# Six-layer local attention: the guard of the l2 norm moves from a maximum on the sums of squares into the multiply that applies the norm

### What does this kernel compute?

```python
DIM, DEPTH, HEADS, DIM_HEAD, WINDOW = 128, 6, 16, 64, 32
def l2norm(t):
    return t / jnp.maximum(jnp.linalg.norm(t, axis=-1, keepdims=True), 1e-12)
def attn_layer(x, Wqkv, qs, ksc, Wo):
    q, k, v = jnp.split(x @ Wqkv, 3, -1)          # each split into 16 heads of 64
    q = l2norm(q) * qs
    k = l2norm(k) * ksc
    q = q * cos * scale + rotate_half(q) * sin * scale
    k = k * cos * inv + rotate_half(k) * sin * inv
    out = local_attention(q, k, v)                # windows of 32, each looks at itself and the one before
    return out @ Wo
for i in range(DEPTH):
    x = attn_layer(shift_tokens(x), Wqkv[i], ...) + x
    x = ffn_layer(shift_tokens(x), ...) + x
```

### What does the change do?

The maximum on the sums of squares and its semaphore are gone. The logarithm now waits for the sum itself and adds a bias of 1e-35, from a tile of 128x1 that GpSimd fills once at the start. The multiply that applies the norm becomes a `scalar_tensor_tensor`, which takes the minimum of the factor and 1e12 and multiplies it by the projection in the bank; the broadcast factor is now its first operand and the bank its second.

```diff
             e.memset(start[:, 128:256], 0.0).then_inc(start_set, 1)
+            e.memset(g.tiny[:, :], 1e-35)
             e.memset(half[:, :], -0.5).then_inc(half_set, 1)
...
                 rn = self.rn[:, n % 2, :]
-                e.wait_ge(*self.ss_max.of(l, n))
-                e.activation(rn, self.ss[:, n % 2, :], ACT.Ln).then_inc(self.log.sem, 1)
+                e.wait_ge(*self.ssum.of(l, n))
+                e.activation(rn, self.ss[:, n % 2, :], ACT.Ln, bias=g.tiny[:, :]).then_inc(self.log.sem, 1)
...
                 e.tensor_reduce(ss, self.sq[:, n % 2, :].rearrange("p (h d) -> p h d", h=8), AX.X, ALU.add).then_inc(self.ssum.sem, 1)
-                e.wait_ge(*self.ssum.of(l, n))
-                e.tensor_scalar(ss, ss, 1e-24, None, ALU.max).then_inc(self.ss_max.sem, 1)
                 yield self.beat(l, PART[n] + B["hat"])
...
-                e.tensor_tensor(hat, self.B[n % 2][:, :].rearrange("p (h d) -> p h d", h=8), bc(self.rn[:, n % 2, :], DH), ALU.mult).then_inc(self.hatted.sem, 1)
+                e.scalar_tensor_tensor(hat, bc(self.rn[:, n % 2, :], DH), 1e12, self.B[n % 2][:, :].rearrange("p (h d) -> p h d", h=8),
+                                       ALU.min, ALU.mult).then_inc(self.hatted.sem, 1)
```

More of the change, by code:

```diff
@@ L163, in shared_tiles @@
     g.ident, g.mean_of, g.centred, g.eps = sb("ident", [128, 128]), sb("mean_of", [128, 128]), sb("centred", [128, 128]), sb("eps", [128, 1])
+    g.tiny = sb("tiny", [128, 1])
     g.x_all, g.y_all = sb("x_all", [128, TOK]), sb("y_all", [128, TOK])
@@ L724, in __init__ @@
                 self.y1, self.xs = sb("y1", [128, T]), sb("xs", [128, T])
-                self.qk, self.squared, self.ssum, self.ss_max = done("qk", PARTS), done("squared", PARTS), done("ssum", PARTS), done("ss_max", PARTS)
+                self.qk, self.squared, self.ssum = done("qk", PARTS), done("squared", PARTS), done("ssum", PARTS)
                 self.log, self.rnorm, self.hatted = done("log", PARTS), done("rnorm", PARTS), done("hatted", PARTS)
```

### Where does the old version spend its time?

The page is one execution under the profiler, slowest core; times in us unless marked ns, Lnnn a source line. Parts: engine busy times, 40 slices in busy tenths (PEclk is TensorE's granted clock), DMA queues, the critical chain, the costliest instruction groups (busy, mean ns, idle before and its releaser), DMA issues. The chain is left out here.

```text
span 905.1 us, 16857 instructions; the slowest of 8 cores (897.9 to 905.1 us)
## 1 busy us (share of the span) xinstructions
PE 751.5 (83%) x6229; PEld 516.9 (57%) x6229; DVE 672.7 (74%) x1360; ACT 546.9 (60%) x1270; POOL 426.3 (47%) x432
## 2 busy tenths in 40 slices
PE   6978999998989888888988898779884878698883
PEld 4844676566646655664566466557674756144461
DVE  4549985998699689959895988235699647889545
ACT  4225866677667776667776787446672637256542
POOL 2616763675467357627672575040898081700000
PEclk9777888799999999999999999869896888589997
DMA  8211100330131014101500110030201001100000
GB/s 242 89 32 42 42 2 1 89 117 1 41 112 55 2 41 125 42 1 42 156 10 2 41 42 2 1 94 0 77 1 24 24 3 52 33 10 2 1 1 12
DMA packets 18594, 38.67 MB, mean 43 GB/s; under 512 B 6216, under 2 KB 12360, under 8 KB 16464
## 3 DMA queue, kind: packets, MB, share of 16 engines
q1 hardware_dynamic: 18512, 37.59, 14.8%
HBM read 24.21 MB, written 0.26 MB: 27 GB/s over the span
## 5 line engine op out<-in xcount | busy, mean ns | idle before, releaser
L1018 POOL TENSOR_TENSOR wb_work<-wb_work,wb_tab 128x256 f32<-128x256 f32 x192 | 171.5, 914 | 115.3 <-DVE wb_work L945 114.8
L761 PE MATMUL bank<-wb_w_qkv,wb_ysh 128*128 128x512 f32 x192 | 112.5, 678 | 0.8 <-DVE wb_work L945 0.3
L1029 POOL TENSOR_TENSOR wb_pr<-wb_pr,wb_den 128x512 f32<-128x512 f32 x48 | 55.9, 1165 | 86.4 <-DVE wb_den L974 86.4
L945 DVE TENSOR_TENSOR wb_work<-bank,wb_rn 128x512 f32<-128x512 f32 x96 | 66.0, 687 | 17.6 <-ACT wb_rn L863 17.5
L937 DVE TENSOR_REDUCE wb_ss<-wb_work 128x8 f32<-128x512 f32 x96 | 65.1, 678 | 17.5 <-ACT wb_work L857 17.5
L767 PE MATMUL bank<-ident,wb_work 128*128 128x128 f32 x384 | 61.9, 288 | 18.6 <-POOL wb_work L1023 10.3
L952 DVE TENSOR_TENSOR wb_work<-wb_work,wb_tab 128x512 f32<-128x512 f32 x96 | 71.9, 749 | 1.7 <-issue 0.2
L767 PEld LDWEIGHTS bank<-ident,wb_work 128*128 128x128 f32 x384 | 44.9, 145 | 48.3 <-POOL wb_work L1023 20.5
L857 ACT ACTIVATE wb_work<-bank 128x512 f32<-128x512 f32 x96 | 56.7, 592 | 24.8 <-PE bank L761 23.9
L780 PE MATMUL bank<-wb_w_qkv,wb_ysh 128*128 128x512 f32 x96 | 56.3, 671 | 15.2 <-DVE wb_ysh L999 9.3
L1023 POOL TENSOR_TENSOR wb_work<-wb_work 128x512 f32<-128x512 f32 x48 | 64.1, 1336 | 9.8 <-DVE wb_work L952 3.8
(11 more groups left out here) (478 smaller groups left out, 1869.9 us busy)
## 6 DMA issues: line engine op xcount, KB each, us to landing
wb_w_qkv<-in_L_ffn_Wqkv SPq DMA_DIRECT2D x6, 1536.0 KB, 9.8
wb_vs<-wb_v SPq DMA_DIRECT2D x12, 768.0 KB, 5.2
wb_w_o<-in_wb_wo SPq DMA_DIRECT2D x6, 512.0 KB, 10.3
wb_w<-in_L_ffn_W SPq DMA_DIRECT2D x6, 341.0 KB, 10.4
wb_vs<-wb_v SPq DMA_DIRECT2D x12, 128.0 KB, 5.3
wb_w<-in_wb_w SPq DMA_DIRECT2D x6, 192.0 KB, 10.4
sk_operands<-sk_PQ SPq DMA_DIRECT2D x2, 512.0 KB, 5.3
wb_scales<-in_wb_scales SPq DMA_DIRECT2D x6, 128.0 KB, 3.3
```

The costliest lines, as they stand in the source:

```text
L761: e.matmul(self.B[n % 2][:, :], self.ysh[:, 128 * t:128 * t + 128], w.w_qkv[:, l % 2, f:f + 512], start=True, stop=True).then_inc(self.qk. ...
L945: e.tensor_tensor(hat, self.B[n % 2][:, :].rearrange("p (h d) -> p h d", h=8), bc(self.rn[:, n % 2, :], DH), ALU.mult).then_inc(self.hatte ...
L1018: a = e.tensor_tensor(rb[:, :, o:o + 32], hat[:, :, s:s + 32], tab[:, l % 2, 2 * j + 1, t:t + 1, o:o + 32].to_broadcast([128, 8, 32]), ALU ...
```

### How fast was the old version?

| | |
|---|---|
| time, median of 2 runs | 908.93 us (902.42 and 915.43) |
| profiled execution: its own time | 906.87 us |
| profiled execution: span of the slowest core (core 3) | 905.1 us |
| spans of the 8 cores | 897.9 to 905.1 us |
| busy PE / PEld / DVE / ACT / POOL | 83% / 57% / 74% / 60% / 47% of the span |
| the maximum (L939), first and last start | 65.1 and 553.5 us |

### What did the forecast say?

VectorE (84% busy) and TensorE (matmuls 89%) were taken to share the limit in the six layers. Of 47 us net off VectorE (52.8 less 5.6), about half, 25 us, was to show, from 908.93 to 884 us, range 864 to 903 us.

### What happened to the run time?

New time over old: 0.984, so faster.

| | before | changed |
|---|---|---|
| median | 903.68 us (6 runs, 902.42 to 915.43) | 889.37 us (7 runs, 886.67 to 908.72) |
| ratio | | 0.984, 95% interval 0.9819 to 0.986 |
| span of the slowest core in the profile | 905.1 us | 891.4 us |

The changed kernel is 1.6% faster, 14.3 us between the medians. The median of before is now that of six runs; the 908.93 us that the prediction started from was that of two.

A forecast was written before the change was run, and what follows sets the result against it.

The forecast's parts named there:

- the change takes 52.8 us off VectorE, 47 us net: On VectorE: 96 maxima of 550 ns go, 52.8 us; the multiply adds 5.6 us, so VectorE loses 47 us net.
- the new multiply costs 58 ns more each, 5.6 us: The multiply applying the norm on VectorE: 745 ns as scalar_tensor_tensor against 687 ns as tensor_tensor, 96 x 58 ns = 5.6 us.
- the logarithm's bias costs nothing: The bias added to the logarithm on ScalarE should cost nothing.
- about half of what VectorE loses shows in the time: Of VectorE's 47 us, 25 us show; VectorE falls to about 74% of the six layers and TensorE then leads.
- each maximum is also a piece of a part's chain: Between the sum and the logarithm, each maximum is also about 0.6 us of a part's chain.
- The way to the other side: The new multiply waits for GpSimd, some 500 ns more each, eating the 47 us: about 915 us; no chance of its own.

The follow-up runs named there:

- the first kernel: Changed kernel plus a 128x8 scratch maximum behind each sum of squares, without a wait for that sum, its result unused: 889.04 us, ratio 0.9823.
- the second: Changed kernel plus a 128x8 scratch maximum behind each sum of squares that also waits for that sum, its result unused: 903.88 us, ratio 1.0001.

### Why was the prediction right, and where its steps missed?

The kernel was forecast at 884 us with a range of 864 to 903 us, and takes 889.37 us: right in direction and inside the range. The likeliest class was missed, though: a gain of over 2% had a chance of 0.68, and the gain is 1.6%, which had 0.27. The forecast gain was 25 us, the measured one 14.3 us. That 884 us came within 6 us of the result is partly luck: the gain was taken off 908.93 us, a median of two runs, and off the later 903.68 us it would have given 879 us.

**Main cause of the measured gain.** VectorE no longer stands in a tiny instruction that waits for GpSimd. The maximum of 128x8 took 172 ns when it began with GpSimd idle (24 of 96 cases) and 676 ns on the mean when GpSimd was in an instruction (72 cases), and 69 of these 72 ended 0.02 to 0.03 us behind the end of that instruction. With that wait taken out and the maximum kept in its place (done as a reduction, which takes 170 ns always), the kernel was 1.4% faster than before (ratio 0.9863, 0.9811 to 0.9916). The third of the six layers, from VectorE's last store of the second layer's output to that of the third, fell at the same granted clock from 84.8 us to 83.6 to 83.7 us, and with the whole change to 82.6 to 82.7 us; for the fourth layer (core 0, the same clock) it was 84.8, 83.2 and 82.6 us. So the wait is about half of the gain in the third layer and 1.6 of 2.2 us in the fourth.

With the changed kernel and such a wait put back on VectorE, by a scratch maximum whose result nobody uses (477 ns each, with 9.1 us of idle time ahead of them in all), the kernel took 903.88 us, a ratio of 1.0001 (0.997 to 1.0033): the gain was gone. VectorE's program is one fixed order, so whatever came next in it stood behind that wait. The rest of the gain is the step itself, less what replaces it, 0.17 us of VectorE and of the chain: with the maximum left out altogether the third layer took 82.3 to 82.4 us. TensorE's granted clock was higher as well, 1.00 in most layers against 0.98 in most before; in the third layer 0.98 in place of 1.00 cost 0.6 to 0.9 us. What raised it isn't shown.

**Step: the change takes 52.8 us off VectorE, 47 us net.** This step failed, and it is the largest miss. VectorE's busy time fell by 27.0 us, from 672.7 to 645.7 us. The prediction saw that a maximum of 8 columns took 550 ns, and took that as a price of the instruction. Some 16 us of it (96 x 170 ns) were the instruction, the other 36 us a wait, and 23 us of the wait came back elsewhere: the cosine multiply, with both operands in SBUF, went from 749 to 894 ns (13.9 us), and the rotation's sum from 687 to 874 ns (9.0 us). That they come back because the maximum no longer waits is shown by the kernel with the reduction in its place, where the two took 875 and 867 ns. How much of the kernel's time these moved waits cost was not isolated.

**Step: the new multiply costs 58 ns more each, 5.6 us.** Wrong: 683 ns against 687 ns. The price of 745 ns came from an instruction of the same form with a bf16 input; what made that one longer was not tested.

**Step: the logarithm's bias costs nothing.** Wrong: a bias from a tile took it from 210 to 301 ns, 8.7 us of ScalarE, and it stands on the chain of every part. With the bias alone taken out of the changed kernel, the third layer, delimited as above, fell from 82.6 to 82.7 us to 82.3 to 82.4 us on all 8 cores, the length that it has with the maximum left out and nothing in its place. So in that layer the bias costs 0.3 us and is all that the replacement costs. By the times the replacement costs more, 0.984 of before (0.9819 to 0.986) against 0.9773 (0.9742 to 0.9805), some 5 to 6 us, of which six such layers make some 2 us; the rest stays open. The kernel without the bias took 0.9797 (0.975 to 0.9844), which meets both. The Trainium skill, page "ScalarE: Activation LUTs", section "What ACT_TABLE_LOAD costs", gives about 93 ns for each operand of 128x1 read through a pointer; the trace agrees, with 91 ns.

**Step: about half of what VectorE loses shows in the time.** The number held: 14.3 of 27.0 us is 53%, the forecast was 25 of 47, also 53%, and in the third layer it is 2.2 of 4.9 us, 45% (VectorE's busy time went from 71.65 to 66.79 us). But it is no rate of exchange, and that it came out equal is partly luck: a copy of 0.21 us put on ScalarE in each part's chain took nothing from VectorE and cost 1.1%. The reason given, that VectorE falls to 74% of the six layers and TensorE then leads, held in its order only: in the third layer VectorE fell from 84% to 81%, and TensorE's matmuls were at 87% and 88%.

**Step: each maximum is also a piece of a part's chain.** Right, and it counts by itself: a copy of 0.21 us on ScalarE between the logarithm and the exponential, which takes nothing from VectorE, brought the kernel without a maximum from 0.9773 of before (0.9742 to 0.9805) to 0.9887 (0.9836 to 0.9938), and the third layer from 82.4 to 83.3 us, about half of the 8 x 0.21 = 1.7 us of a stream's 8 parts.

**The way to the other side** (the new multiply waits for GpSimd, 915 us) didn't come: on core 3 the 96 new multiplies took 673 to 690 ns, though 44 began inside a GpSimd instruction. That rival had its mechanism right and its instruction wrong. The new multiply reads one operand from PSUM; the multiply and the sum that wait read both from SBUF, and the `tensor_scalar` that waited read its one operand there.

### What carries over to other kernels?

When a tiny instruction takes several times what its size asks, look at the spread of its durations and at what GpSimd does at its end. If it waits, its removal can give less than its busy time, since a later instruction with two SBUF operands can inherit the wait: here 27.0 of 52.8 us were given. Another form may rid one of the wait at once: here a reduction over pairs took 170 ns where the `tensor_scalar` took 550 ns, with the guard kept. And a guard folded into a free slot isn't free if the slot is a bias from a tile: here it added 91 ns to each logarithm, on the chain, and 0.3 us to a layer. When the times of two kernels are too close to tell apart, compare one layer between the same two stores at the same granted clock: it repeated within 0.1 us over the cores.

### What was not expected of the hardware?

- A wait of this kind hangs on one or two tenths of a microsecond. The same `tensor_scalar` took 249 ns on the mean when it began 0.08 us before the end of the reduction ahead of it, and 477 ns when it began 0.11 us behind that end (0.03 us in 16 of 96 cases): in 51 of the 96 cases of the first kernel (core 6) a GpSimd instruction began 0.02 to 0.04 us behind it, and in the second such an instruction came first. The kernels took 889.04 us and 903.88 us.
- A reduction of 128x16 to 128x8 took 169 to 171 ns in all 96 cases, though 78 of them (core 3) began while GpSimd was in an instruction; the `tensor_scalar` of 128x8 took 170 to 1216 ns.
- An activation of 128x8 took 210 ns with no bias tile and 301 ns with one.
